# A forward transform whose columns are first copied, channel by channel, by GpSimd

## The chip, the cores and the metric

The kernel runs as one program on the 8 cores of a Trainium2 chip, in one launch. Each core writes its own eighth of the output (8 of 64 images). The metric is the device time in microseconds of the slowest core.

## What is computed

The input `x` has the shape (64, 64, 64, 32): depth, height h, width w and 32 channels, all float32. Four layers of the form `x = x + conv(groupnorm(x))` follow one another. The first is a spectral convolution over all three axes; it is the one that the change touches:

```python
def _gn(v, G=16, eps=1e-5):
    g = v.reshape(B_, H_, W_, G, C_ // G)
    m = jnp.mean(g, axis=(1, 2, 4), keepdims=True)
    s = jnp.var(g, axis=(1, 2, 4), keepdims=True)
    return ((g - m) / jnp.sqrt(s + eps)).reshape(v.shape)

# layer 0
X = jnp.fft.rfftn(x, s=(127, 127, 127), axes=(0, 1, 2), norm='ortho')
oc1 = jnp.einsum('dhwi,iodhw->dhwo', X[:16, :16, :16, :], w1)    # and three more corners of the spectrum
y = jnp.fft.irfftn(out_ft, s=(127, 127, 127), axes=(0, 1, 2), norm='ortho')[:64, :64, :64, :]

x = x + _L0_conv_ref(_gn(x), w1r, w1i, ..., w4r, w4i)    # spectral, 3 axes
x = x + _L1_conv_ref(_gn(x), grid, W)                    # splines per channel
x = x + _L2_conv_ref(_gn(x), W, b)                       # binarised 3x3 convolution
x = x + _L3_conv_ref(_gn(x), W)                          # spectral, 2 axes
```

The spectral weights of layer 0 are 128 MiB. Since the transform runs over the depth, every core needs all 64 images and all these weights.

## The kernel before

The kernel has three phases. `phase_forward` (L233) transforms all of `x` over h and w and takes the statistics of the group norm. `phase_depth` (L506) transforms over the depth, multiplies with the weights and goes back over the depth for the core's own images. `phase_images` (L950) does the rest of layer 0 and layers 1 to 3 on the core's own images; the change does not touch it.

**The forward phase** works on 32 pairs of images (`NP`). A pair is 128 partitions (h and the two depths) by `ROW` = 2,048 elements (w and c, the channel innermost), 1 MB. Six buffers `X` (L244) hold pairs: they are the halves of three 16 KB tiles that later hold weights, namely `once[1]`, `w_buf[4]` and `once[0]`.

For each pair n:

- SP (L278) loads it (`load`, L279) once `used` (L282) says that the pair six before has been read: by all three banks of `over_h` (`s_h`) and by the statistics (`s_bn`). SP also loads weights in this loop: 12 pieces of half-tiles (`PIECE_AT`, L261), which are half-tiles 0, 1 and 2, one piece after every second pair up to 23.
- TensorE's `over_h` (L426) does the transform over h. Its stationary operand is the image itself: `xi[:, 2 * g + c2]`, the 64 columns w of one channel, which lie 32 elements (128 bytes) apart. The moving operand is the table `fh` with 68 columns. The two channels of a group use the two halves of the array's columns (`tile_position` 0 and 64). The 16 groups are spread over three PSUM banks (`BANKS`: 6, 5 and 5 groups). In the profile each of the 32 matmuls of a pair is two matmul instructions and two weight loads, so a pair has 64 of each at L437.
- ScalarE's `keep_rows` (L313) copies each bank to `rows`, TensorE's `over_w` (L441, L448) does the transform over w, and ScalarE's `keep_turned` (L322) copies its second half to `turn`.
- VectorE does `statistics` (L350, eight `bn_stats` at L355) of pair s and then `spectra` (L358, two operations at L365) of pair s - 1. In batches of eight pairs it turns the statistics into means and variances (`deviations`, `variances`).
- GpSimd (L340) only sets two constants and, at the end, computes the reciprocal root at L346, for which it waits for VectorE.

After the loop TensorE transposes the spectra in 32 chunks (`turn_chunk`, L469, L476), and ScalarE and VectorE write them back (`put_back`, L270, at L311 and L274). On TensorE the order of a step is `over_h` bank 0 of pair s, `over_w` of pair s - 1, then `over_h` banks 1 and 2 of pair s (L483 to L498).

**The weights.** There are 64 half-tiles of 2 MB. `Layer0` (L184) holds seven of them at first (`FIRST`): five in the ring `w_buf` and two in `once`. `RING, EARLY = 5, 4` names the tile of the ring, `w_buf[EARLY]`, that holds pairs during the forward phase. After SP's loop (L302) half-tile 3 is loaded with no further wait, and half-tiles 4, 5 and 6 after pairs 27, 29 and 31 have been used, since their tiles held `X[2:4]`, `X[4:6]` and `X[0:2]`.

**The depth phase.** GpSimd and VectorE normalise the spectra (`normalise`, L552; operations at L555, L562 and L565), TensorE transforms (`transform`, L709, L720) and forms the products with the weights (`products`, L726, L746), VectorE sums them. SP's loop (L591) refills a tile of the ring as soon as the products of the half-tile in it are done (L593, issue at L222).

The waits in `used` before the change are these:

```python
            def used(n):
                sp.wait_ge(s_h, len(BANKS) * (n + 1))
                sp.wait_ge(st.s_bn, n + 1)
```

Of the kernel before, what the change touches and what calls it, by code (L numbers as in the profile page):

```python
# [16 lines left out]
ACT = mybir.ActivationFunctionType  # L17
AX_X = mybir.AxisListType.X

D = H = W = 64  # L20
C = 32
G = 16
PAIR = 2
NP = D // PAIR
# [13 lines left out]
ROW = W * C  # L38
# [145 lines left out]
class Layer0:  # L184


    RING, EARLY = 5, 4
    FIRST = RING + 2
    PIECES = 4

# [42 lines left out]
def phase_forward(nc, x, consts, l0):  # L233
# [5 lines left out]
    with ExitStack() as ctx:  # L239
        pl = Places(nc, ctx, "A")  # L240
        BUFS = 6

        last, (once, turned) = l0.w_buf[l0.EARLY], l0.once
        X = [tile[:, half * ROW:(half + 1) * ROW] for tile in (turned, last, once) for half in range(2)]  # L244
        rows = [pl.sb(f"rows{p}", [128, G, 2, KHP * PAIR]) for p in range(2)]
        turn = [pl.sb(f"turn{p}", [128, 8 * KHP * PAIR]) for p in range(2)]
        fh = pl.sb("fh", [128, 2 * PAIR * KHP])
# [6 lines left out]
        warm = pl.sb("warm", [128, 512], BF16)  # L254
        x_in = [pl.sem(f"x_in{p}") for p in range(BUFS)]
        s_h, s_rows, s_w, s_turn, s_z = pl.sem("h"), pl.sem("rows"), pl.sem("w"), pl.sem("turn"), pl.sem("z")
        s_t, s_back = pl.sem("t"), {e: pl.sem(f"back_{e}") for e in ("act", "dve")}
        xv = x.rearrange("(n d) h w c -> n h d (w c)", d=PAIR)
        block = ctx.enter_context(nc.Block())
        BANKS = [(0, 6), (6, 11), (11, 16)]  # L260
# [5 lines left out]
        RING = [*P_h, *P_z[0], *P_z[1]]  # L266
# [10 lines left out]
        @block.sync  # L277
        def _(sp):  # L278
            def load(s):  # L279
                sp.dma_start(X[s % BUFS], xv[s]).then_inc(x_in[s % BUFS], 16)  # L280

            def used(n):  # L282
                sp.wait_ge(s_h, len(BANKS) * (n + 1))
                sp.wait_ge(st.s_bn, n + 1)

            load(0)
            sp.dma_start(fh[:], consts["fh0"]).then_inc(s_const, 16)
            load(1)
            sp.dma_start(fw[:], consts["fw0"]).then_inc(s_const, 16)
            load(2)  # L290
            for dst, name in ((st.avg, "avg0"), (st.mine, "mine0"), (ident, "ident")):
                sp.dma_start(dst[:], consts[name]).then_inc(s_stat_in, 16)
            for s in range(3, BUFS):
                load(s)
            for dst, name in ((l0.fd, "fd0"), (l0.ed, "ed0"), (l0.diag, "diag8"), (l0.box, "box0")):
                sp.dma_start(dst[:], consts[name]).then_inc(l0.tables_in, 16)
            for s in range(NP - BUFS):
                used(s)
                load(s + BUFS)
                if s in PIECE_AT:  # L300
                    l0.load_piece(sp, *PIECE_AT[s])
            for half, n in ((l0.EARLY - 1, None), (l0.EARLY, NP - 5), (l0.RING, NP - 3), (l0.RING + 1, NP - 1)):  # L302
                if n is not None:
                    used(n)
                for piece in range(l0.PIECES):
                    l0.load_piece(sp, half, piece)

# [32 lines left out]
        @block.gpsimd  # L340
        def _(pool):
            pool.memset(warm[:], 1.0).then_inc(s_warm, 1)
            pool.memset(st.mhalf[:], -0.5).then_inc(st.s_mh, 1)
            pool.wait_ge(st.s_mh, 1)
            pool.wait_ge(st.s_ve, 1)
            pool.tensor_tensor(l0.rstd[:], st.ve[:], st.mhalf[:], ALU.pow).then_inc(st.s_root, 1)  # L346

        @block.vector
        def _(dve):
            def statistics(s):  # L350

                dve.wait_ge(x_in[s % BUFS], 16 * (s // BUFS + 1))
                by_group = X[s % BUFS].rearrange("p (w a b c) -> p w a c b", a=G // 2, b=2, c=2)
                for pair in range(G // 2):
# [64 lines left out]
        @block.tensor  # L419
        def _(pe):  # L420
            def keep_warm(times):

                for n in range(times):
                    pe.matmul(P_z[1][1][:, :], warm[:, 0:128], warm[:, :], start=True, stop=True)

            def over_h(n, b):  # L426

                if b == 0:
                    pe.wait_ge(x_in[n % BUFS], 16 * (n // BUFS + 1))
                if n >= 1:  # L430
                    pe.wait_ge(s_rows, len(BANKS) * (n - 1) + b + 1)
                lo, hi = BANKS[b]
                width = 2 * PAIR * KHP
                xi = X[n % BUFS].rearrange("p (w c) -> p c w", c=C)
                for g in range(lo, hi):
                    for c2 in range(2):
                        ins = pe.matmul(P_h[b][c2 * 64:c2 * 64 + 64, (g - lo) * width:(g - lo + 1) * width],  # L437
                                        xi[:, 2 * g + c2], fh[:, :], start=True, stop=True, tile_position=(0, c2 * 64))
                ins.then_inc(s_h, 1)

            def over_w(n):  # L441

                pe.wait_ge(s_rows, len(BANKS) * (n + 1))
                if n >= 2:
                    pe.wait_ge(s_z, 2 * (n - 1))
                for ri in range(2):
                    for half in range(2):
                        ins = pe.matmul(P_z[n % 2][ri][half * 64:half * 64 + 64, 0:FULL], fw[:, ri],  # L448
                                        rows[n % 2][:, half * 8:half * 8 + 8, ri], start=True, stop=True,
                                        tile_position=(0, half * 64))  # L450
                ins.then_inc(s_w, 1)

            def means(q):

                pe.wait_ge(st.s_bn, st.BATCH * (q + 1))
                if q >= 1:
                    pe.wait_ge(st.s_own, 2 * q)
                    pe.wait_ge(st.s_dev, q)
                pe.matmul(st.p_mean, st.avg[:, :], st.batch(q).rearrange("p n a s -> p (n a) s")[:, :, 1::3],
                          start=True, stop=True).then_inc(st.s_pmean, 1)  # L460

            def spreads(q):

                pe.wait_ge(st.s_squares, q + 1)
                pe.wait_ge(st.s_own, 2 * q + 1)
                pe.matmul(st.p_var, st.avg[:, :], st.squares[:].rearrange("p n g -> p (n g)"),
                          start=True, stop=True).then_inc(st.s_pvar, 1)

            def turn_chunk(c):  # L469

                j, quad = divmod(c, 2)
                if c >= len(RING):
                    before = c - len(RING)
                    pe.wait_ge(s_back[("act", "dve")[before % 2]], before // 2 + 1)
                for g in range(4):
                    ins = pe.transpose(RING[c % len(RING)][:, g * 128:g * 128 + 128],  # L476
                                       by_pair[:, j, 4 * quad + g].rearrange("p s d -> p (s d)"), ident[:, :])
                ins.then_inc(s_t, 1)

            pe.wait_ge(s_warm, 1)  # L480
            keep_warm(39)
            pe.wait_ge(s_const, 32)
            for s in range(NP + 1):  # L483
                if s < NP:
                    over_h(s, 0)
                if s == 1:
                    pe.wait_ge(s_stat_in, 48)
                if s in MEAN_AT:
                    means(MEAN_AT[s])
                if s in VAR_AT:  # L490
                    spreads(VAR_AT[s])
                if s == NP:
                    means(3)
                if s >= 1:
                    over_w(s - 1)
                if s < NP:
                    over_h(s, 1)
                    over_h(s, 2)  # L498
            pe.wait_ge(s_z, 2 * NP)
            for c in range(CHUNKS):  # L500
                turn_chunk(c)
                if c == 1:
                    spreads(3)
# [446 lines left out]
def phase_images(nc, x, keep, conv3_w, images_dram, spectra3_dram, mixed_dram, out):  # L950

    with ExitStack() as ctx:
# [6 lines left out]
        four = pl.sb("four", [128, 4, ROW])  # L959
        X = [four[:, p] for p in range(2)]  # L960

# [169 lines left out]
        def load_images(eng, i, images):  # L1131

            for d2 in images:
                eng.dma_start(IM[i % 2][d2 * 64:d2 * 64 + 64], images_dram[:, i * PAIR + d2].rearrange("g r e f -> g (r e) f")
                              ).then_inc(im_in[i % 2], 16)
# [62 lines left out]
        def _(sp):  # L1198
            def load(i):
# [3 lines left out]
                if i > 0:  # L1203
                    load_images(sp, i, (0, 1))
                sp.dma_start(X[i % 2], xv[i]).then_inc(x_in[i % 2], 16)

# [834 lines left out]
```

## Time and profile before

| what | us |
|---|---|
| median of 2 runs, slowest core | 877.61 (876.36 to 878.86) |
| the profiled execution, its own time | 881.42 |
| span of its slowest core (core 6) | 879.6 |
| spans of its eight cores | 867.1 to 879.6 |
| TensorE, VectorE, ScalarE, GpSimd busy | 681.3, 543.5, 267.9, 167.0 |
| DMA | 211.30 MB, mean 240 GB/s |

The rows below are of core 6 in the profiled execution, in microseconds from the start of its span unless marked otherwise. Engines are PE (TensorE's matmuls), PEld (its weight loads, which run beside the matmuls), DVE (VectorE), ACT (ScalarE), POOL (GpSimd) and SPq (SyncE's queue, which issues DMAs). A row of a group names line, engine and operation, output<-input with shapes and the number of instructions; after the first bar stand the busy time and the mean nanoseconds of one, after the second the idle time of the engine just before them and what ended it. Busy time of a pipelined engine is the union of its instructions, so 1,408 matmuls of 285 ns each can be busy for 90.8 us.

### The profile page before, as it was taken

The numbers are of one execution on the slowest core, as the hardware profiler recorded it, in microseconds if no ns is written. First come the engines' busy times: TensorE is split into PE (matmuls) and PEld (weight loads), VectorE is DVE, ScalarE is ACT, GpSimd is POOL, SyncE is SP. The second block draws the span as 40 slices with busy tenths as digits, with TensorE's granted clock in tenths as the row PEclk, the third lists the DMA queues.
The fourth block names the chain that finished last, engine by engine and source line by source line (L and its number), as shares of the span: only waits on it lengthen the run. The fifth ranks groups of instructions, "written<-read, shape, count | busy, mean of one in ns | idle before, by whom it ended". The sixth has DMA issues, their size and how long they took to land. (4 is left out here: it accounts for less than half of the span.)

```text
span 879.6 us, 20697 instructions; the slowest of 8 cores (867.1 to 879.6 us)
## 1 busy us (share of the span) xinstructions
PE 681.3 (77%) x8927; PEld 474.2 (54%) x8927; DVE 543.5 (62%) x1092; ACT 267.9 (30%) x431; POOL 167.0 (19%) x204
## 2 busy tenths in 40 slices
PE   8999999977965576676656567556799999889667
PEld 5999999864633243443433344235235443457566
DVE  1877676697963458656455567326788697744214
ACT  1333333342310111111011111002777577743111
POOL 0000000069699700000000000003432224110000
PEclk9999999988986788877787887668899999999798
DMA  8987777616999999999999999936574417443453
GB/s 260 340 270 285 266 266 271 240 48 209 326 307 314 349 338 343 344 342 334 330 343 339 340 339 337 316 85 166 138 209 101 136 33 184 135 138 79 117 147 145
DMA packets 46999, 211.30 MB, mean 240 GB/s; under 512 B 16488, under 2 KB 27080, under 8 KB 33468
## 3 DMA queue, kind: packets, MB, share of 16 engines
q1 hardware_dynamic: 39462, 199.83, 69.6%
q0 software_dynamic: 2528, 6.25, 2.6%
q10 hardware_dynamic: 4918, 3.89, 1.5%
q8 instruction: 71, 1.16, 0.5%
q14 instruction: 20, 0.16, 0.1%
HBM read 183.22 MB, written 9.44 MB: 219 GB/s over the span
## 5 line engine op out<-in xcount | busy, mean ns | idle before, releaser
L746 PE MATMUL B_pm<-L_w,B_sz 128*32 128x256 f32 x1984 | 169.6, 502 | 123.4 <-DMA L_w<-in_L_conv_w 119.4
L746 PEld LDWEIGHTS B_pm<-L_w,B_sz 128*32 128x32 f32 x1984 | 76.6, 138 | 200.2 <-issue 90.5
L665 DVE TENSOR_TENSOR B_cross<-B_pm,L_diag 128x1024 f32<-128x1024 f32 x63 | 77.2, 1225 | 125.4 <-PE B_pm L746 124.0
L632 ACT ACTIVATE B_sz<-B_pd 32x256 f32<-32x256 f32 x128 | 47.9, 374 | 226.5 <-PE B_pd L720 223.7
L437 PEld LDWEIGHTS A_ph<-A_fh,L_once 128*64 128x64 f32 x1408 | 91.9, 220 | 3.4 <-DMA A_fw<-table_fw 1.9
L437 PE MATMUL A_ph<-A_fh,L_once 128*64 128x68 f32 x1408 | 90.8, 285 | 1.4 <-DMA A_fw<-table_fw 1.4
L670 DVE TENSOR_REDUCE B_r<-B_cross 128x128 f32<-128x1024 f32 x63 | 76.9, 1220 | 2.2
L311 ACT ACTIVATE A_rows<-A_ph 128x340 f32<-128x340 f32 (+1 forms) x96 | 45.4, 473 | 94.7 <-PE A_ph L437 94.7
L355 DVE BATCH_NORM_STATS2 A_bn<-L_once 128x6 f32<-128x256 f32 x176 | 59.3, 410 | 17.8 <-DMA A_ident<-table_ident 17.8
L720 PEld LDWEIGHTS B_pd<-L_fd,L_modes 64*128 64x128 f32 x512 | 57.5, 308 | 15.3 <-issue 15.3
L1349 ACT ACTIVATE C_square<-C_wk,K_shut 128x2048 f32<-128x2048 f32 x32 | 63.1, 1994 | 7.3 <-DVE C_wk L1498 7.3
L1734 PE MATMUL C_pu<-C_square,K_cb 128*32 128x512 f32 x384 | 54.6, 639 | 13.6 <-DVE C_ub L1511 11.2
L720 PE MATMUL B_pd<-L_fd,L_modes 64*128 64x128 f32 x512 | 60.6, 391 | 5.4 <-DVE L_modes L565 5.4
L700 DVE COPY B_sz<-B_pd 32x256 f32<-32x256 f32 x120 | 50.8, 423 | 17.9 <-PE B_pd L720 14.6
L548 POOL DMA_DIRECT2D K_im<-B_y x2 | 1.4, 678 | 277.6 <-ACT B_y L632 277.6
L1741 PE MATMUL C_pf<-C_square,K_ca 128*32 128x512 f32 x384 | 52.3, 613 | 0.0
L365 DVE TENSOR_TENSOR L_modes<-A_pz,A_turn 128x256 f32<-128x256 f32 x64 | 24.4, 425 | 41.1 <-ACT A_turn L311 41.1
L1498 DVE TENSOR_SCALAR C_wk<-C_copies,K_low,K_high 128x2048 f32<-128x2048 f32 x32 | 43.9, 1400 | 0.0
L562 POOL TENSOR_TENSOR L_modes<-L_modes,B_part 128x256 f32<-128x256 f32 x60 | 43.3, 742 | 2.3
L437 PEld LDWEIGHTS A_ph<-A_fh,L_w 128*64 128x64 f32 x640 | 41.9, 219 | 0.9
L632 ACT ACTIVATE B_y<-B_py 128x128 f32<-128x128 f32 x32 | 8.9, 277 | 108.8 <-PE B_py L760 108.4
L437 PE MATMUL A_ph<-A_fh,L_w 128*64 128x68 f32 x640 | 41.5, 284 | 0.0
(193 smaller groups left out, 942.5 us busy)
## 6 DMA issues: line engine op xcount, KB each, us to landing
L_w<-in_L_conv_w SPq DMA_DIRECT2D x56, 2048.0 KB, 27.7
L_once<-in_x SPq DMA_DIRECT2D x22, 1024.0 KB, 7.2
L_w<-in_x SPq DMA_DIRECT2D x10, 1024.0 KB, 8.0
L_w<-in_L_conv_w SPq DMA_DIRECT2D x20, 512.0 KB, 8.7
C_copies<-C_xt SPq DMA_DIRECT2D x40, 128.0 KB, 4.1
L_once<-in_L_conv_w SPq DMA_DIRECT2D x8, 512.0 KB, 7.1
C_four<-in_x_own SPq DMA_DIRECT2D x4, 1024.0 KB, 10.7
C_copies<-in_L_conv_W SPq DMA_DIRECT2D x2, 2048.0 KB, 11.6
```

The source lines that it names most:

```text
L311: return act.activation(dst, src, ACT.Copy)
L355: ins = dve.bn_stats(st.bn[:, s, pair, :], by_group[:, :, pair])
L437: ins = pe.matmul(P_h[b][c2 * 64:c2 * 64 + 64, (g - lo) * width:(g - lo + 1) * width], xi[:, 2 * g + c2], fh[:, :], start=True, stop=True, ...
L632: return act.activation(dst, src, ACT.Copy)
L665: dve.tensor_tensor(cross[:], P_m[half][:, :].rearrange("p (n b) -> p n b", b=8), l0.diag[:].unsqueeze(1).broadcast_to([128, 128, 8]), ALU ...
L670: dve.tensor_reduce(R[t % 2][:, 2 * half:2 * half + 2].rearrange("p k s o -> p (k s o)"), cross[:], AX_X, ALU.add).then_inc(s_r, 1)
L700: operands(dve, lambda d, s: dve.tensor_copy(d, s), 1, t // 2 + 1)
L720: ins = pe.matmul(P_d[:, kg * 128:kg * 128 + 128], by_depth[rows, 4 * quad:4 * quad + 4, :, :, :, kw, ri] .rearrange("p j a c g -> p (j a ...
L746: ins = pe.matmul(P_m[half][kg * 32:kg * 32 + 32, at:at + 256], SZ[kw % 2][:, 2 * half + k2, hh * 4 + kg, 2 * s:2 * s + 2] .rearrange("p r ...
L1349: act.activation(QK[n % 4], WK[n % 3], ACT.Square, bias=shut[:, n % KG:n % KG + 1]).then_inc(s_q, 1)
L1734: ins = pe.matmul(PU[w4 * C:w4 * C + C, :], CB[:, g], QK[n % 4][:, w4 * 512:w4 * 512 + 512], start=(g == 0), stop=(g == KG - 1), tile_posi ...
L1741: ins = pe.matmul(PF[w4 * C:w4 * C + C, :], CA[:, g], QK[n % 4][:, w4 * 512:w4 * 512 + 512], start=(g == 0), stop=(g == KG - 1), tile_posi ...
```

## The change

GpSimd gets a loop over the 32 pairs. For each pair it waits until the pair has landed, and then copies it in three instructions, one for each bank, from the order (w, c) to the order (c, w) in a buffer `XN`: an instruction reads the channels of its groups, for each channel 64 elements that lie 128 bytes apart, and writes them side by side. `XN` is a double buffer, the two halves of the tile `once[1]`; from the third pair on a bank's copy waits until `over_h` has read that bank of the pair two before. `over_h` waits for the copy of its bank (`s_order`) instead of the load, and takes its stationary operand from `XN`. The statistics still read `X`. SP's `used` waits for the copies in place of the matmuls.

Since `once[1]` is taken, the six buffers `X` move to `once[0]`, `w_buf[3]` and `w_buf[4]`. `EARLY` is 3. SP's loop is unchanged: it loads half-tiles 0 to 2. Half-tile 3 now waits for pair 27, 4 for pair 29, 5 for pair 31, and 6 for all banks of `over_h`.

```diff
-    RING, EARLY = 5, 4
+    RING, EARLY = 5, 3
...
-        last, (once, turned) = l0.w_buf[l0.EARLY], l0.once
-        X = [tile[:, half * ROW:(half + 1) * ROW] for tile in (turned, last, once) for half in range(2)]
+        early, last, (once, ordered) = l0.w_buf[l0.EARLY], l0.w_buf[l0.EARLY + 1], l0.once
+        X = [tile[:, half * ROW:(half + 1) * ROW] for tile in (once, early, last) for half in range(2)]
+        XN = [ordered[:, half * ROW:(half + 1) * ROW].rearrange("p (c w) -> p c w", c=C) for half in range(2)]
...
+        s_order = pl.sem("order")
...
             def used(n):
-                sp.wait_ge(s_h, len(BANKS) * (n + 1))
+                sp.wait_ge(s_order, len(BANKS) * (n + 1))
                 sp.wait_ge(st.s_bn, n + 1)
...
-            for half, n in ((l0.EARLY - 1, None), (l0.EARLY, NP - 5), (l0.RING, NP - 3), (l0.RING + 1, NP - 1)):
+            for half, n in ((l0.EARLY, NP - 5), (l0.EARLY + 1, NP - 3), (l0.RING, NP - 1), (l0.RING + 1, None)):
                 if n is not None:
                     used(n)
+                else:
+                    sp.wait_ge(s_h, len(BANKS) * NP)
                 for piece in range(l0.PIECES):
                     l0.load_piece(sp, half, piece)
...
             pool.memset(st.mhalf[:], -0.5).then_inc(st.s_mh, 1)
+            for n in range(NP):
+                pool.wait_ge(x_in[n % BUFS], 16 * (n // BUFS + 1))
+                by_channel = X[n % BUFS].rearrange("p (w c) -> p c w", c=C)
+                for b, (lo, hi) in enumerate(BANKS):
+                    if n >= 2:
+                        pool.wait_ge(s_h, len(BANKS) * (n - 2) + b + 1)
+                    pool.tensor_copy(XN[n % 2][:, 2 * lo:2 * hi], by_channel[:, 2 * lo:2 * hi]).then_inc(s_order, 1)
...
             def over_h(n, b):
 
-                if b == 0:
-                    pe.wait_ge(x_in[n % BUFS], 16 * (n // BUFS + 1))
+                pe.wait_ge(s_order, len(BANKS) * n + b + 1)
                 if n >= 1:
                     pe.wait_ge(s_rows, len(BANKS) * (n - 1) + b + 1)
                 lo, hi = BANKS[b]
                 width = 2 * PAIR * KHP
-                xi = X[n % BUFS].rearrange("p (w c) -> p c w", c=C)
                 for g in range(lo, hi):
                     for c2 in range(2):
                         ins = pe.matmul(P_h[b][c2 * 64:c2 * 64 + 64, (g - lo) * width:(g - lo + 1) * width],
-                                        xi[:, 2 * g + c2], fh[:, :], start=True, stop=True, tile_position=(0, c2 * 64))
+                                        XN[n % 2][:, 2 * g + c2], fh[:, :], start=True, stop=True, tile_position=(0, c2 * 64))
                 ins.then_inc(s_h, 1)
```

## Rows read from the trace of the kernel before

**Rows 1.** The page's slices: 40 equal parts of the span, 22 us each.

```profile
PE   8999999977965576676656567556799999889667
...
GB/s 260 340 270 285 266 266 271 240 48 209 326 307 314 349 338 343 344 342 334 330 343 339 340 339 337 316 85 166 138 209 101 136 33 184 135 138 79 117 147 145
```

**Rows 2.** Stretches: length; PE, PEld, DVE, ACT, POOL busy; granted clock, DMA share, GB/s.

```profile
60.00:80.00 20.00, 20.00 (x297) 18.85 (x295) 14.80 (x46) 7.28 (x16) 0.00 (x0) 1.00 0.69 253
180.00:190.00 10.00, 8.05 (x74) 7.81 (x72) 8.39 (x13) 5.98 (x10) 3.95 (x3) 1.00 0.00 0
190.00:196.00 6.00, 2.53 (x22) 2.56 (x24) 5.54 (x6) 0.00 (x0) 5.92 (x5) 0.54 0.01 3
300.00:350.00 50.00, 32.26 (x336) 19.43 (x336) 31.71 (x48) 7.09 (x20) 3.21 (x5) 0.80 1.00 340
```

**Rows 3.** Instruction groups: the products of the depth phase.

```profile
L746 PE MATMUL B_pm<-L_w,B_sz 128*32 128x256 f32 x1984 | 169.6, 502 | 123.4 <-DMA L_w<-in_L_conv_w 119.4
```

**Rows 4.** Order of time: start, length, engine, line, operation, count, [idle before <-releaser].

```profile
157.30 1.13 PE L448 MATMUL A_pz<-A_rows,A_fw 128*64 128x272 f32 x8
157.99 4.16 PEld L437 LDWEIGHTS A_ph<-A_fh,L_once 128*64 128x64 f32 x64
158.22 4.07 PE L437 MATMUL A_ph<-A_fh,L_once 128*64 128x68 f32 x64
...
159.63 2.70 DVE L355 BATCH_NORM_STATS2 A_bn<-L_once 128x6 f32<-128x256 f32 x8
...
161.99 0.73 PEld L448 LDWEIGHTS A_pz<-A_rows,A_fw 128*64 128x64 f32 x8
162.06 1.14 PE L448 MATMUL A_pz<-A_rows,A_fw 128*64 128x272 f32 x8
...
166.87 1.14 PE L448 MATMUL A_pz<-A_rows,A_fw 128*64 128x272 f32 x8
...
172.62 0.76 DVE L365 TENSOR_TENSOR L_modes<-A_pz,A_turn 128x256 f32<-128x256 f32 x2 [0.57 <-ACT A_turn L311]
...
203.98 0.33 SPq L222 DMA_DIRECT2D L_w<-in_L_conv_w  x1
```

**Rows 5.** Instruction groups: TensorE's matmuls and weight loads at L437 and L1698.

```profile
L437 PEld LDWEIGHTS A_ph<-A_fh,L_once 128*64 128x64 f32 x1408 | 91.9, 220 | 3.4 <-DMA A_fw<-table_fw 1.9
L437 PE MATMUL A_ph<-A_fh,L_once 128*64 128x68 f32 x1408 | 90.8, 285 | 1.4 <-DMA A_fw<-table_fw 1.4
...
L1698 PE MATMUL C_pb<-K_fh,C_x 128*64 128x64 f32 x512 | 16.5, 223 | 1.1 <-ACT C_x L1341 1.1
...
L1698 PEld LDWEIGHTS C_pb<-K_fh,C_x 128*64 128x64 f32 x512 | 15.5, 138 | 5.3 <-issue 4.0 <-ACT C_x L1341 1.3
```

**Rows 6.** GpSimd: instruction groups of the whole trace, and one row of its order.

```profile
L562 POOL TENSOR_TENSOR L_modes<-L_modes,B_part 128x256 f32<-128x256 f32 x60 | 43.3, 742 | 2.3
L565 POOL TENSOR_TENSOR L_modes<-L_modes,L_rstd 128x512 f32<-128x512 f32 x30 | 35.5, 1184 | 2.4
...
L555 POOL TENSOR_TENSOR B_part<-L_mean,L_box 128x256 f32<-128x256 f32 x30 | 19.7, 657 | 6.0 <-POOLq L239 6.0
...
L620 POOL MEMSET B_sz<- 128x2048 f32 x1 | 1.8, 1803 | 0.0
...
L342 POOL MEMSET A_warm<- 128x512 bf16 x1 | 0.5, 524 | 0.3 <-POOLq L2013 0.3
...
177.66 5.45 POOL L346 TENSOR_TENSOR L_rstd<-A_ve,A_mhalf 128x32 f32<-128x32 f32 x1 [176.33 <-DVE A_ve L413]
```

**Rows 7.** DMA issues (KB each, median us to landing) and SP's longest wait, to 220 us.

```profile
L_once<-in_x SPq DMA_DIRECT2D x22, 1024.0 KB, 7.2
...
L_w<-in_L_conv_w SPq DMA_DIRECT2D x20, 512.0 KB, 8.7
...
SPq L280 <- PE A_ph L437: 76.1, 24, 4.0
```

## The prediction

> **What bounds the kernel now.** I read the page's slices first. TensorE is 90% busy or more in the first eight of 40 slices (176 us), where the DMA moves some 270 GB/s; then comes one slice with 48 GB/s, and after it a long run of slices near 340 GB/s [rows 1]. So there are two stages with two limits. The table of stretches says it finer: in the forward stage TensorE is busy all the time and its weight-load side 94%, at a granted clock of 1.00, with DMA at 253 GB/s; from 180 to 196 us DMA moves next to nothing; from 300 to 350 us DMA is full at 340 GB/s and TensorE is busy 65% [rows 2]. The instruction groups confirm the second stage: the products at L746 wait 119.4 us for weights [rows 3].
>
> The order of time at the end of the stage shows the hand-over. The last `spectra` of the forward stage runs at 172.62 for 0.76 us, so the forward stage ends at 173.4 us; the first refill of the ring of weight buffers (L222) is issued at 203.98, when the first products are done, and from there DMA is the bound [rows 2, 4]. Between the two lie the 32 chunks of transposes, the normalisation and the first transform, 30.6 us that no DMA limits. So a microsecond saved in the forward stage moves the DMA-bound stretch one microsecond earlier, and the end with it, as long as the seven first half-tiles are there.
>
> Inside the forward stage a pair takes 4.80 us: 64 matmuls of `over_h` (4.07) and eight of `over_w`, and the pattern comes back after 4.76 and 4.81 us (L448 at 157.30, 162.06, 166.87) [rows 4]. The weight-load side has 4.16 + 0.73 = 4.89 us of spans in it, so it is the full one [rows 4]. It loads 64 columns per matmul, each 128 bytes from the next; the mean load takes 220 ns, and 1,408 of the stage's 2,048 matmuls keep TensorE for 90.8 us, 64 ns each [rows 5]. L1698, in a later stage, is the same form with the columns side by side: 128x64 loads, 64 columns moved instead of 68, two column groups. There a load takes 138 ns and 512 matmuls keep TensorE for 16.5 us, 32 ns each [rows 5].
>
> **The change part by part.**
> TensorE: 64 matmuls at 32.2 ns, times 68/64 for the wider moving operand, is 2.19 us; `over_w` stays at 4.80 - 4.07 = 0.73. A pair then needs 2.9 us of TensorE in place of 4.8. The bound from the other side is no gain, 4.8, if the step of 128 bytes is not what makes the loads slow; I take 2.9, as L1698 differs in little else (one slice serves two matmuls in a row, but is loaded for each [rows 5]).
>
> VectorE: untouched. 2.70 for the statistics and 0.76 for the spectra, 3.46 us, make with the batch work of the statistics some 3.65 us per pair: VectorE is busy 14.80 of 20 us in a stretch of 4.2 pairs, 3.55 each [rows 2, 4]. ScalarE is busy 7.28 of the 20 us, no limit [rows 2].
>
> DMA: 32 loads of 1,024 KB and, in the loop, 12 pieces of 512 KB are 39.8 MB [rows 7]; at the 340 GB/s of the full stretch [rows 2] 117 us, so the last pair cannot land before about 120 us, and in the first 24 pairs DMA asks for 3.85 us a pair. This is a floor for the forward stage: 120 + one copy and a drain of 4 us = 128.
>
> GpSimd: this is the new term, and no row shows a copy. It is 2,048 elements a partition and pair, in three instructions, read one element at a time with a step of 128 bytes. GpSimd has nothing else to do before 177.66 us, where its power instruction starts, and that waits for VectorE [rows 6]. Bounds: two memsets, 512 elements in 524 ns and 2,048 in 1,803, give 0.83 ns per element and 0.10 us fixed, so 2.0 us a pair as the lower end. Two-input operations of the next stage give 442 ns for 256 elements more (742 to 1,184), 1.73 ns per element and 0.30 us fixed [rows 6]. They read runs of two elements at that same step, so they hold 128 address steps per 256 elements. If the whole price is one of steps, it is 3.45 ns each, and the copy with its 2,048 steps takes 7.1 + 0.9 = 8.0 us: the upper end. What speaks against that end: L555 reads no such step and still takes 657 ns for 256 elements, only 85 less than L562, so the 128 steps, read and written, cost 0.66 ns each. I take the memset's 0.83 plus this 0.66, 1.5 ns per element: 3.07 us, plus three times 0.10 to 0.30, is 3.4 to 4.0 us. The two-input price for all elements gives 3.8 to 4.4. I take 4.0 us. It is then GpSimd that sets the pace, just above DMA (3.85) and VectorE (3.65), and TensorE waits a quarter of the time.
>
> A rule of the Trainium skill speaks against this change: GPSIMD Engine Reference, section 7 (Performance pitfalls for Q7 kernels), says that reads whose step is over 8 bytes cost about 2.9 cycles an element instead of 1.9. At the 1.2 GHz of its section 1 that is an estimate of 4.95 us a pair before fixed costs, and the sum below would come to 884 to 903 us. The small difference of L562 and L555 [rows 6] agrees less well with it; no row settles it.
>
> Waits: the first copy starts when the first pair lands, about 8 us by the median landing of 7.2 us [rows 7]; TensorE starts at 13.67 because of a table, so the start costs nothing while two pairs can be copied before. Copy n waits for `over_h` of n - 2 bank by bank; TensorE is faster, so it does not bite. Behind the waiting copies on GpSimd is only the power instruction. The x buffers now come free after the copy, not after the matmul: SP waits less than its 76.1 us on L437 [rows 7].
>
> Three early half-tiles: the fourth (2 MB) moves behind pair 27. Four half-tiles, 8.4 MB, then follow the last pairs, 25 us at 340 GB/s. With pair 27 copied at about 124 us they are in at 150, some 17 us before the first products could ask for them. The empty DMA between the stages [rows 2, 4] hides this edit; without that cover it would cost up to 6 us for the half-tile moved.
>
> Sum: with T us per pair on GpSimd the forward stage ends at 8 + 32 T + 4 (the last matmuls, evacuations and spectra), which for T = 4.0 is 140 us, 33.4 less than 173.4. The profiled execution took 881.4 us around a span of 879.6, so it comes to 720 + 32 T = 848; the median of the runs is 3.8 lower, which gives **844 us**.
>
> **The rivals.**
> A, slower: the copy pays by address step. Place: GpSimd in each of the 32 pairs. Halfway between my 1.5 and the 3.45 ns per step, 2.47 ns, it takes 5.1 + 0.6 = 5.7 us, and the time is 716 + 32 x 5.7 = 898 us; at 3.45 it is 971. It decides from T = 4.8, where GpSimd is no faster than TensorE was, and is over 2% slower from T = 5.6 on. For it: one element per step is just what no row has. Against: the 85 ns of L562 over L555 [rows 6].
>
> B, TensorE doesn't gain: either dense loads are not what makes L1698 fast, and 4.8 us stay (878 us), or its waits cost it the clock. Where TensorE was busy 2.53 of 6 us the granted clock was 0.54, and 0.80 where it was busy 65% [rows 2]. At the lower level (1.2 GHz) 2.9 us become 5.8, which for a whole stage would be 902 us; but then TensorE has no idle left, as in the stage of today at 1.00, so it cannot stay there. For the whole stage I hold neither likely.
>
> C, the copy is middling, T from 4.5 to 5.0: 860 to 876 us.
>
> D, the copy is so fast that DMA takes over: the stage ends at 128 us, and the time is 836 - 4 = 832 us. It is the lower edge of my forecast, as 4.0 and 3.85 are near each other.
>
> **How the numbers follow.** The forecast with D (T up to 4.5, 832 to 860 us) has 0.62; A 0.25, of which 0.13 lies over 895 us; B 0.05; C 0.08. A measurement of this kernel can tell about 2% from no change, that is, under 860.1 (T under 4.5) and over 895.2 (T over 5.6). So faster 0.62, same 0.12 + 0.05 + 0.08 = 0.25, slower 0.13. The range is 833 to 900: D at the lower end, A's own time at the upper one, with about 0.1 left out above and a little below. The likeliest case alone has 833 to 860.
>
> **What would show it.** Right: L437 at 32 to 35 ns per matmul and weight loads of about 138 ns; copies of 1.1 to 1.5 us; TensorE waiting for GpSimd in the forward stage; the last L365 near 140 us; the first refill of the ring some 30.6 us after it; the stretch from there to the end as long as before. Wrong: copies of together over 4.5 us a pair; L437 still at 64 ns; DMA busy between the end of the forward stage and the first products, which would mean that the half-tiles come late; or a stage after the first that is longer than before.

## The result, and the profile after

The changed kernel takes 864.19 us (median of 11 runs, 860.75 to 876.11) against 878.61 us before (10 runs). The ratio is 0.985, with an interval of 0.981 to 0.988. Run once more beside the experiments it was 864.75 against 880.88, 0.981 (0.975 to 0.986). It gained some 15 us; 34 were forecast. The ratio lies within the 2% that the prediction counted as no change, though the interval is clear of 1. The medians hold all timed executions; the ratios leave out those in which the cores of one die ran some per cent longer at a lower granted clock, such as the one of 876.11 us. The profiled execution took 863.22 us, with a span of 861.4 on core 4.

The page's slices of the changed kernel (21.5 us each, to be read against [rows 1]):

```profile
PE   8759878867846665666675566647799999889867
...
POOL 5998988296999200000000000005412224110000
PEclk9987999869967677878677888668899999999988
...
GB/s 261 321 344 270 317 333 206 242 88 312 296 314 346 332 334 343 341 341 338 339 345 342 335 340 342 253 118 172 134 218 99 99 73 149 149 129 81 120 151 146
```

TensorE now has gaps, GpSimd is busy nearly throughout the stage, and the slice of empty DMA comes at 172 us instead of 176. The gain is thus in the forward stage, as forecast, but it is short. Groups of the stage (busy us, mean ns | idle before), against [rows 5]:

```profile
L446 PE MATMUL A_ph<-A_fh,L_once 128*64 128x68 f32 x2048 | 77.4, 231 | 20.5 <-issue 13.3
L446 PEld LDWEIGHTS A_ph<-A_fh,L_once 128*64 128x64 f32 x2048 | 73.8, 144 | 30.0 <-issue 15.1
```

GpSimd's copies, by shape:

```profile
L354 POOL COPY L_once<-L_w 128x640 f32<-128x640 f32 x40 | 52.0, 1336 | 3.5 <-PE A_ph L446 3.4
...
L354 POOL COPY L_once<-L_w 128x768 f32<-128x768 f32 x20 | 30.9, 1547 | 1.5 <-DMA L_w<-in_x 1.2 <-PE A_ph L446 0.2
L354 POOL COPY L_once<-L_once 128x640 f32<-128x640 f32 x24 | 30.7, 1315 | 4.7 <-PE A_ph L446 4.6
...
L354 POOL COPY L_once<-L_once 128x768 f32<-128x768 f32 x12 | 18.5, 1543 | 8.4 <-DMA L_once<-in_x 7.1 <-PE A_ph L446 1.2
```

The 2,048 matmuls keep TensorE for 77 us, 2.4 a pair, instead of some 132; the forecast was 2.19 a pair. The copies keep GpSimd for 132.1 us, 4.13 a pair, where 4.0 were forecast. Both prices came out near the forecast. What was not foreseen stands in the order of time from 47 us on:

```profile
47.15 10.48 POOL L354 COPY L_once<-L_w 128x640 f32<-128x640 f32 x8
...
51.07 0.32 DVE L390 TENSOR_TENSOR A_dev<-A_bn,A_pstat 128x128 f32<-128x128 f32 x1
51.30 0.28 DVE L382 TENSOR_TENSOR A_own_mean<-A_pstat,A_mine 128x128 f32<-128x128 f32 x1
...
51.50 11.49 DVE L394 SCALAR_TENSOR_TENSOR A_dev<-A_dev 128x128 f32<-128x128 f32 x1
...
57.55 5.29 POOL L354 COPY L_once<-L_once 128x768 f32<-128x768 f32 x4
63.02 0.33 DVE L396 TENSOR_TENSOR A_squares<-A_dev,A_bn 128x128 f32<-128x128 f32 x1
63.26 2.71 DVE L366 BATCH_NORM_STATS2 A_bn<-L_w 128x6 f32<-128x256 f32 x8
63.40 0.80 PE L475 MATMUL A_pstat<-A_squares,A_avg 128*128 128x128 f32 x2 [6.61 <-DVE A_squares L396]
...
67.42 2.64 POOL L354 COPY L_once<-L_once 128x640 f32<-128x640 f32 x2 [4.59 <-PE A_ph L446]
```

L394 is the square of the deviations on VectorE: 128 elements a partition, both inputs in SBUF. It takes 0.28 us where GpSimd is quiet, and here 11.49. L390 and L382, each with one input in PSUM, run beside the same copies in 0.3 us. L394 ends at 62.99, just after GpSimd's unbroken run of copies ends at 62.84. That run ended because GpSimd's two buffers were full: TensorE waited for L396 behind L394 (L475, 6.61 us) and freed none. The first L394 takes 11.0 to 11.6 us on all eight cores, the second 1.1 to 8.0, the third 0.5 to 1.0; in the sum a core spends 16.2 us in its four L394, of which some 15 are waits.

Not every wait lasts that long. The third batch, on the same core:

```profile
128.82 10.83 POOL L354 COPY L_once<-L_w 128x640 f32<-128x640 f32 x8 [1.25 <-PE A_ph L446]
...
129.81 0.52 DVE L394 SCALAR_TENSOR_TENSOR A_dev<-A_dev 128x128 f32<-128x128 f32 x1
130.37 1.33 DVE L396 TENSOR_TENSOR A_squares<-A_dev,A_bn 128x128 f32<-128x128 f32 x1
```

Here L394 and L396, which also has two inputs in SBUF, end while eight copies follow one another without a gap: L394 just after the first of them, L396 just after the second. In the first three batches of all eight cores, each of the 24 L394 ends 0.15 us after the end of a copy. In 14 cases this is the last copy before GpSimd has a gap, in 9 the copy that was under way although the next follows at once, and in one the fourth of seven. Which of these it will be, the runs don't explain.

The stretches (length; busy PE, PEld, DVE, ACT, POOL; clock, DMA), against [rows 2]:

```profile
40.00:60.00 20.00, 14.21 (x300) 11.11 (x294) 18.14 (x31) 7.78 (x17) 20.00 (x16) 0.98 0.99 340
60.00:80.00 20.00, 14.77 (x268) 12.43 (x270) 19.96 (x54) 6.30 (x14) 15.41 (x13) 0.71 0.81 270
...
120.00:140.00 20.00, 16.72 (x361) 14.17 (x359) 15.68 (x46) 8.65 (x20) 17.09 (x14) 0.91 0.61 220
...
150.00:160.00 10.00, 7.70 (x42) 6.15 (x43) 5.51 (x15) 2.00 (x4) 0.00 (x0) 0.66 1.00 312
...
180.00:190.00 10.00, 6.84 (x62) 4.56 (x62) 7.45 (x12) 2.99 (x8) 9.53 (x13) 0.55 0.11 26
```

A busy VectorE in the stretch from 40 us is 31 instructions instead of some 45: it is counted busy while it waits. DMA is full at first and then too is let down (220 GB/s at 120 us). SP, which issues the loads, now waits for VectorE's statistics (36.9 us before, the longest 6.8) and hardly for the copies. Its waits to 160 us (total, times, longest), against [rows 7]:

```profile
SPq L286 <- DVE A_bn L366: 105.4, 29, 14.9
SPq L282 <- POOL L_once L354: 2.8, 6, 0.7
```

The last spectra and the first refill, against [rows 4]:

```profile
154.10 0.76 DVE L376 TENSOR_TENSOR L_modes<-A_pz,A_turn 128x256 f32<-128x256 f32 x2 [1.43 <-ACT A_turn L315]
...
187.24 7.62 SPq L222 DMA_DIRECT2D L_w<-in_L_conv_w  x3
```

In the mean of the eight cores the last spectra instruction starts at 152.7 us (172.1 before), the first refill at 185.2 (203.2), and the span is 855.4 (874.8). The stage gives 19.4 us, the refill keeps 18.0 of them, the span 19.4. The medians differ by only 14.4 us: the trace before was taken from an execution 2.8 us above its median, the one after from an execution 1.0 below, and the rest is that the slowest core counts.

### The profile page after: what moved, and what is told of

The parts are those of the page before. It is cut to its first block and busy times, and to the rows that moved or that the text cites. A ratio compares the mean times of both kernels' runs of the same rounds, so it can differ in the third digit from the quotient of the medians.

```text
span 861.4 us, 20885 instructions; the slowest of 8 cores (851.1 to 861.4 us)
## 1 busy us (share of the span) xinstructions
PE 633.5 (74%) x8927; PEld 417.9 (49%) x8927; DVE 556.8 (65%) x1092; ACT 267.7 (31%) x431; POOL 295.0 (34%) x300
## 5 line engine op out<-in xcount | busy, mean ns | idle before, releaser
L755 PE MATMUL B_pm<-L_w,B_sz 128*32 128x256 f32 x1984 | 167.1, 496 | 126.9 <-DMA L_w<-in_L_conv_w 123.7
L446 PE MATMUL A_ph<-A_fh,L_once 128*64 128x68 f32 x2048 | 77.4, 231 | 20.5 <-issue 13.3
L446 PEld LDWEIGHTS A_ph<-A_fh,L_once 128*64 128x64 f32 x2048 | 73.8, 144 | 30.0 <-issue 15.1
L354 POOL COPY L_once<-L_w 128x640 f32<-128x640 f32 (+1 forms) x60 | 80.7, 1407 | 5.0 <-PE A_ph L446 3.6
L729 PEld LDWEIGHTS B_pd<-L_fd,L_modes 64*128 64x128 f32 x512 | 57.4, 308 | 16.2 <-issue 16.2
L709 DVE COPY B_sz<-B_pd 32x256 f32<-32x256 f32 x120 | 50.8, 423 | 17.7 <-PE B_pd L729 14.4
L366 DVE BATCH_NORM_STATS2 A_bn<-L_w 128x6 f32<-128x256 f32 x160 | 54.0, 410 | 0.0
L354 POOL COPY L_once<-L_once 128x640 f32<-128x640 f32 (+1 forms) x36 | 48.2, 1391 | 13.0 <-DMA L_once<-in_x 7.1
L366 DVE BATCH_NORM_STATS2 A_bn<-L_once 128x6 f32<-128x256 f32 x96 | 32.3, 411 | 16.9 <-DMA A_ident<-table_ident 16.9
```

What stands on the lines that cost most here:

```text
L354: pool.tensor_copy(XN[n % 2][:, 2 * lo:2 * hi], by_channel[:, 2 * lo:2 * hi]).then_inc(s_order, 1)
L366: ins = dve.bn_stats(st.bn[:, s, pair, :], by_group[:, :, pair])
L729: ins = pe.matmul(P_d[:, kg * 128:kg * 128 + 128], by_depth[rows, 4 * quad:4 * quad + 4, :, :, :, kw, ri] .rearrange("p j a c g -> p (j a ...
L755: ins = pe.matmul(P_m[half][kg * 32:kg * 32 + 32, at:at + 256], SZ[kw % 2][:, 2 * half + k2, hh * 4 + kg, 2 * s:2 * s + 2] .rearrange("p r ...
```

## The experiments

"Stage" is the start of the last spectra instruction, in the mean of eight cores; ratios are to the kernel before, on the same chip. It took 880.88 us beside c1 and e1 to e3, 879.87 beside e4 to e7, and 879.16 beside e8 to e11.

| run | stage, us | time, us | ratio (interval) |
|---|---|---|---|
| before | 172.1 | 878.61 | |
| the changed kernel | 152.7 | 864.19 | 0.985 (0.981 to 0.988) |
| c1, once more | 154.7 | 864.75 | 0.981 (0.975 to 0.986) |
| e1, squares on ScalarE | 148.4 | 858.58 | 0.975 (0.972 to 0.978) |
| e2, GpSimd pauses | 147.6 | 859.37 | 0.977 (0.972 to 0.981) |
| e3, two-input operation three times | 156.1 | 868.15 | one run |
| e4, dense loads, no copies | 140.8 | 848.07 | 0.965 (0.962 to 0.969) |
| e5, copies made and unused | 172.1 | 882.58 | 1.004 (1.002 to 1.006) |
| e6, three early half-tiles alone | 172.2 | 879.29 | 0.998 (0.995 to 1.002) |
| e7, ScalarE shares the copies | 148.8 | 858.31 | 0.976 (0.970 to 0.982) |
| e10, as e4, weights after the loop | 135.6 | 841.72 | 0.957 (0.955 to 0.959) |
| e9, as e1, weights after the loop | 144.2 | 855.98 | 0.973 (0.971 to 0.975) |
| e8, as e7, weights after the loop | 144.7 | 855.58 | 0.974 (0.972 to 0.976) |
| e11, changed kernel, weights after the loop | 158.8 | 870.14 | 0.990 (0.988 to 0.991) |

**c1.** No edit.

> The changed kernel once more, as the reference for its neighbours on the same chip. The same theory for all: 0.985 of the kernel before, the first scalar_tensor_tensor of VectorE (two SBUF inputs) again some 11 us long on every core.

The ratio fits. The long L394 moved: on cores 0, 4 and 6 the first one takes 1.28, 6.27 and 9.12 us, and the second 10.74, 9.85 and 8.98. How long it waits varies from run to run, so this part of the expectation was too narrow.

**e1.** The two operations with two SBUF inputs are gone from VectorE (shortened; semaphores left out):

```diff
-    dve.scalar_tensor_tensor(st.dev2[:], st.dev[:], float(2 * W), st.dev[:], ALU.mult, ALU.mult)
-    dve.tensor_tensor(wide[2], wide[1], ours[:, :, 2::3], ALU.add)
+    act.activation(st.dev2[:], st.dev[:], ACT.Square, scale=float(2 * W) ** 0.5)
...
-    pe.matmul(st.p_var, st.avg[:, :], st.squares[:]..., start=True, stop=True)
+    pe.matmul(st.p_var, st.avg[:, :], st.dev2[:]..., start=True, stop=False)
+    pe.matmul(st.p_var, st.avg[:, :], st.batch(q)...[:, :, 2::3], start=False, stop=True)
```

> The squares of the deviations are taken by ScalarE, and the sum that followed on VectorE is made by a second matmul into the same bank, so that VectorE has no operation with two SBUF inputs in the forward stage. Theory L (such an operation waits for as long as GpSimd's copies follow each other): no VectorE instruction over 3 us in the stage, its last spectra at 141 to 145 us instead of 154.9, the ratio to the kernel before 0.968 to 0.975, 10 to 14 us better than the changed kernel. Rival M (the long instruction is a symptom: memory or the copies set the pace, and the stage would be as long without it): last spectra within 3 us of 154.9, ratio 0.982 to 0.988.

Six us better than its neighbour c1 (single times 857.9 to 861.0 us against 860.7 to 868.6); the stage is 4.3 to 6.3 us shorter, and no VectorE instruction takes over 0.5 us in it. That is L's direction, not M's, but half of its size: 148.4 instead of 141 to 145. Something else takes 4 us; e9 below shows what.

**e2.** All operations as in the changed kernel; GpSimd waits at three places:

```diff
             for n in range(NP):
+                if n in (11, 19, 27):
+                    pool.wait_ge(st.s_squares, n // st.BATCH)
```

> Same operations as the changed kernel, but GpSimd waits before the copies of pairs 11, 19 and 27 until the sums of squares of the batch are done. Theory L: the first scalar_tensor_tensor takes under 5 us (the rest of the copies under way) instead of 11.5, the last spectra come at 143 to 148 us, ratio 0.970 to 0.978. Rival R (the instruction is slow by itself in this kernel, for its operands or its place): it still takes 11 us, and the pause makes the kernel slower, ratio 0.99 or more.

The same instruction (L396 here), on core 0, in the order of time:

```profile
50.02 1.14 DVE L396 SCALAR_TENSOR_TENSOR A_dev<-A_dev 128x128 f32<-128x128 f32 x1
82.81 0.63 DVE L396 SCALAR_TENSOR_TENSOR A_dev<-A_dev 128x128 f32<-128x128 f32 x1
120.04 0.29 DVE L396 SCALAR_TENSOR_TENSOR A_dev<-A_dev 128x128 f32<-128x128 f32 x1
143.97 0.28 DVE L396 SCALAR_TENSOR_TENSOR A_dev<-A_dev 128x128 f32<-128x128 f32 x1
```

On the other cores it takes at most 2.4 us. R falls: operands and place are the same, and the instruction is short once GpSimd stops. Making GpSimd wait shortened the stage on every core (145.5 to 149.9 us, against 150.6 to 160.9 in c1); the time is 5 us less than c1's, with intervals of the ratio that overlap.

**e3.** `for again in range(3):` around that operation.

> The two-input operation of each batch is issued three times instead of once, same output. Alone such an operation takes 0.28 us, so rivals M and R expect 8 x 0.28 = 2.2 us or less more. Theory L: in the first batch the first one already waits until GpSimd has no copy left, so the other two run free at 0.28; in the second and third batch the repeats can wait for further copies of 1.3 to 1.5 us each, together 3 to 15 us more in the stage. This run is the weaker test.

The three together, on core 4:

```profile
50.24 12.07 DVE L395 SCALAR_TENSOR_TENSOR A_dev<-A_dev 128x128 f32<-128x128 f32 x3
89.40 10.18 DVE L395 SCALAR_TENSOR_TENSOR A_dev<-A_dev 128x128 f32<-128x128 f32 x3
130.28 3.59 DVE L395 SCALAR_TENSOR_TENSOR A_dev<-A_dev 128x128 f32<-128x128 f32 x3
154.58 0.94 DVE L395 SCALAR_TENSOR_TENSOR A_dev<-A_dev 128x128 f32<-128x128 f32 x3
```

The stage is 1.4 to 3.4 us longer, hardly above the 2.2 that M allows; the time of one run settles nothing. What the run does show is that the operation waits each time it meets copies: in the third batch the three take 3.6 us (0.8, 1.3 and 1.4), where in the fourth, with GpSimd quiet, they take 0.94. There each wait lasts to the end of one copy, not to the end of the run of copies.

**e4.** One line in the kernel before:

```diff
-                xi = X[n % BUFS].rearrange("p (w c) -> p c w", c=C)
+                xi = X[n % BUFS].rearrange("p (c w) -> p c w", c=C)
```

> The kernel before with one edit: over_h takes 64 neighbouring columns of the pair instead of 64 columns 128 bytes apart, with no copy by GpSimd. It leaves out the sorting by channel, so that it transforms the wrong elements; its time is that of side-by-side weight loads alone. Theory S (the step of the weight loads is what cost 4.8 us a pair): matmuls of over_h at 32 to 34 ns, the stage then bound by DMA and VectorE, last spectra at 128 to 138 us, ratio 0.950 to 0.965. Rival (loads no faster): 4.8 us a pair, ratio 1.00.

S holds: 64 matmuls in 2.06 us instead of 4.07. But without any copy the stage still lasts to 140.8 us, where my floor was 128. A stretch of this run:

```profile
60.00:80.00 20.00, 15.30 (x362) 13.27 (x358) 18.44 (x57) 9.34 (x21) 0.00 (x0) 1.00 1.01 344
...
120.00:140.00 20.00, 17.18 (x386) 14.14 (x382) 18.87 (x60) 9.84 (x22) 0.00 (x0) 1.00 1.00 338
```

DMA is full to the end of the stage, and a pair takes 16.1 us from issue to landing (median), where [rows 7] have 7.2.

**e5.** `over_h` reads `X` as before, and SP waits for `s_h` again; the copies stay.

> The changed kernel, but over_h still reads the pair itself with the step of 128 bytes, and SP frees the pair after over_h; GpSimd's copies are made and waited for, and unused. It is the price of the copies without their gain. Theory L: TensorE sets 4.8 us a pair, the copies take 4.1 of it, so GpSimd pauses 0.7 us in each pair and the two-input operation waits at most for one pair's copies, 4 us; the ratio is 1.000 to 1.012. If the copies also slow other VectorE or TensorE work (rival P), the statistics take over 2.75 us or the matmuls over 66 ns, and the ratio is over 1.015.

L394 takes 1.01 to 1.06 us in the first three batches and 0.28 in the last; statistics and matmuls are as before. The copies alone cost 0.4%. The first batch on core 0:

```profile
60.11 2.59 POOL L354 COPY L_once<-L_w 128x640 f32<-128x640 f32 x2 [1.16 <-PE A_ph L446]
...
60.54 1.01 DVE L394 SCALAR_TENSOR_TENSOR A_dev<-A_dev 128x128 f32<-128x128 f32 x1
61.59 1.31 DVE L396 TENSOR_TENSOR A_squares<-A_dev,A_bn 128x128 f32<-128x128 f32 x1
```

GpSimd does pause in every pair, but L394 does not need the pause: it ends at 61.55, after the first of two copies that follow each other without a gap.

**e6.** The layout and `EARLY = 3` alone.

> The kernel before with the layout of the changed one (three early half-tiles, pairs in once[0], w_buf[3] and w_buf[4]) and nothing else. My theory: DMA is empty between the stages, so this costs nothing, ratio 0.997 to 1.003. Rival: the half-tiles come late and hold the first products, some 6 us, ratio 1.007.

No cost, as forecast.

**e7.** e1, and ScalarE copies bank 2 of pair s + 1 at the end of its step s.

> The version with the squares on ScalarE, and ScalarE also copies the third bank of each pair (640 of 2,048 elements), so that GpSimd has 2.8 us a pair. If GpSimd's 4.1 us a pair still sets the pace there, the last spectra come 3 to 8 us earlier than in that version, down to the floor of VectorE and DMA at 130 to 137 us, ratio 0.955 to 0.968. If VectorE or DMA already sets it, or ScalarE's strided copy takes over 1.5 us, no gain or a loss.

No gain over e1. ScalarE's copy of 640 elements takes 1.36 us, as long as GpSimd's. On core 0 VectorE waits 27.0 us for ScalarE's `keep_turned`; that this comes from ScalarE's own wait for a pair in front of `keep_rows` is my reading, and e8 does not bear it out.

**e10, e9, e8, e11.** In all four SP issues the 12 pieces after its loop:

```diff
                 load(s + BUFS)
-                if s in PIECE_AT:
-                    l0.load_piece(sp, *PIECE_AT[s])
+            for half in range(3):
+                for piece in range(l0.PIECES):
+                    l0.load_piece(sp, half, piece)
```

> The dense loads without copies (wrong elements, as before), and the 12 weight pieces issued after SP's loop instead of inside it. Theory F (DMA, full to 141 us in that run, set its stage, since weights and pairs share it): a pair then asks for 3.1 us of DMA, VectorE's 3.3 to 3.5 us sets the pace, the last spectra come at 128 to 133 us instead of 141, DMA is no longer full in the loop, ratio 0.952 to 0.960. Rival (latency of the chain over engines or TensorE's clock set it): last spectra at 138 us or later, ratio 0.963 or more.

> Squares on ScalarE, and the weight pieces after the loop. Now only GpSimd's 4.1 us a pair are left as a bound: 8 + 32 x 4.1 + 4 = 143 us for the last spectra, against 148 with the pieces in the loop; ratio 0.966 to 0.973. If weights in the loop cost nothing, 148 and 0.975 as before.

> Squares and the third bank's copies on ScalarE, and the weight pieces after the loop. If the waits for pairs were what held this form back (its ScalarE waits for a pair in front of work that others wait for), the last spectra come at 130 to 138 us and the ratio is 0.955 to 0.966, the best of the correct kernels. If ScalarE's 1.36 us per copy is what holds it back, it is no better than 0.970.

> The changed kernel with the weight pieces after the loop and nothing else. Theory L keeps the wait of the two-input operation, theory F takes the sharing of DMA away: last spectra some 4 us before the changed kernel's 150 to 156, ratio 0.975 to 0.983. If the copies then run more closely behind one another, the two-input operation waits longer, and nothing is gained.

e10 confirms F in direction: 5.2 us less stage, 6 us less time, DMA down to 279 GB/s in one stretch; the 128 to 133 us were not reached. What is left fits VectorE, which starts late. Its first statistics, in the kernel before as in all runs, come at 16 to 18 us, though the first pair lands at about 8:

```profile
17.79 4.34 DVE L355 BATCH_NORM_STATS2 A_bn<-L_once 128x6 f32<-128x256 f32 x13 [17.79 <-DMA A_ident<-table_ident]
```

`dve.wait_ge(s_stat_in, 48)` holds them until three tables are in, of which `ident` is the last. In e10 VectorE is then busy for 110 to 111 of the 116 to 122 us up to its last spectra, so that its own bound is some 17 + 111 = 128 us. No run starts it earlier.

e9 lies at 144.2 us, close to the 143 us of 8 + 32 x 4.1 + 4, and it is with e8 the fastest of the kernels that leave nothing out: 23 us under the kernel before. Its ratio is only 0.002 below e1's, which the intervals don't tell apart; its stage is 4.2 us shorter, so the weights in the loop were what took 4 us in e1. e8 gains nothing over it, so sharing the copies with ScalarE is no remedy in this form. e11 is the telling one. The same edit that helps e1's stage lengthens that of the changed kernel to 158.8 us, and its ratio is 0.990 against 0.981 and 0.985, some 4 to 8 us worse. From e9, which ran beside it, it differs by e1's edit alone: the two-input operations cost 14.6 us of stage and 14 us of time here, with intervals far apart. Two or all three of the waits are long (L395 in this kernel), in the sum 24.6 us a core. Core 7:

```profile
52.45 9.45 DVE L395 SCALAR_TENSOR_TENSOR A_dev<-A_dev 128x128 f32<-128x128 f32 x1
88.96 9.57 DVE L395 SCALAR_TENSOR_TENSOR A_dev<-A_dev 128x128 f32<-128x128 f32 x1
125.60 9.48 DVE L395 SCALAR_TENSOR_TENSOR A_dev<-A_dev 128x128 f32<-128x128 f32 x1
158.14 0.28 DVE L395 SCALAR_TENSOR_TENSOR A_dev<-A_dev 128x128 f32<-128x128 f32 x1
```

That GpSimd, with the pairs in time, no longer pauses is my reading of why the waits grew; the four cores with a long third wait end their stage only 1 us later than the others (159.3 and 158.3). Part of the loss may be TensorE's clock: between 60 and 140 us it was granted 0.68 to 0.81 on core 4, against 0.93 to 1.00 on core 0 of e9. No run separates the two. My expectation named this as the case in which nothing is gained; it became a loss.

## Why the prediction was off

- **What bounds the kernel, and that the gain passes through.** Right in the main. The stage's microseconds arrive in the time nearly one for one: 31.3 become 32 in e4, 36.5 become 37 in e10. In e9 27.9 become 23: its cores' spans lie between 834.5 and 855.3 us, and the slowest counts. In the changed kernel it took 32.5 us from the last spectra to the refill instead of 31.1, with a granted clock of 0.66 and 0.55 in stretches there.
- **TensorE, 2.9 us a pair.** Right: in e4 the 64 matmuls take 2.06 us at full clock (2.19 in the sum).
- **GpSimd, 4.0 us.** Nearly right: 4.13, of which 32 pairs make 4 us of stage. The two shapes give (1547 - 1336) / 128 = 1.65 ns per element and 0.28 us fixed, where I had put together 1.5 and 0.1 to 0.3. Rival A did not occur. The rule of the Trainium skill (GPSIMD Engine Reference, section 7, Performance pitfalls for Q7 kernels) has 2.9 cycles an element, an estimate of 2.4 ns at 1.2 GHz; the trace does not agree, as 1.65 ns are 2.0 cycles, and the measurement decides.
- **VectorE, "untouched".** This is the step that failed. Its instructions are untouched, its time is not. Operations with two inputs in SBUF wait for GpSimd's copies: e1 removes the operations, e2 the overlap, and either gives 4 to 7 us of stage back; with the weights after the loop it is 14.6 (e11 against e9). I had costed the batch work at its old duration, and listed what waits behind GpSimd's copies on GpSimd only. I also compared paces (3.65 us a pair against 4.0) and gave VectorE no start: it begins at some 17 us and has 113 us of work before, so its own bound is 130 us, 14 under GpSimd's 144. The 15 us of waits use that up. In the changed kernel VectorE is working or waiting for a copy in 124 to 131 of the 133 to 141 us between its first statistics and its last spectra, and it sets the end of the stage.
- **Waits.** "It does not bite" held for TensorE's pace, not for its waits: GpSimd stood 4.59 us for `over_h` while TensorE stood 6.61 us for L396. SP does wait less for the pairs to be read (2.8 us for the copies, 76.1 for the matmuls before), but 105.4 us for VectorE's statistics instead.
- **DMA, a floor of 128 us.** Missed in size. I divided bytes by the full rate, but the pairs share DMA with weights issued just ahead of and behind them, so each lands late. e4 shows 140.8. Moving the weights behind the loop takes 4.2 us off e1 and 5.2 off e4. The rest of e4's distance from 128 is, as far as e10's trace tells, VectorE's late start and what it still waits. The rows could have told the first part, as I now read them: with three rates within 10% of one another (4.0, 3.85, 3.65 us a pair) the queue is seldom empty, and the landing time of 7.2 us belongs to a queue with room (16.1 in e4).
- **The early half-tiles cost nothing.** Right (e6).

The sum: about 139.5 forecast for the start of the last spectra, + 4 for the copies' size = 144, which e9 shows; + 4 for the weights in the loop = 148, which e1 shows; + 4 to 6 for the waits of the two-input operations = 152.7 to 154.7. The last two depend on their order: without the weights in the loop the waits cost 14.6. Of the forecast 34 us 28 are left in e9's stage and 19 in the changed kernel's. The time lies in rival C's interval (860 to 876 us), but not by its mechanism, as the copies were no slower than 4.13 us. That it lies there is chance. Rival B did not occur as a cause, though the clock fell to 0.71 in the stretch of the long wait.

What stays open: why one wait lasts to the end of a copy and another to the end of nine, and why e9's cores split in two groups (stage at 141 to 142.5 us and at 146 to 147).

## What to carry to other kernels

Before giving GpSimd a long, dense run of work on SBUF, list every VectorE operation of the same stretch that reads two SBUF tensors, and move it (one input from PSUM, another engine) or give GpSimd a wait around it. Count on a wait of up to the whole unbroken run, not of one instruction; what keeps GpSimd supplied can make it worse, as in e11. Give each engine its start as well as its pace: here VectorE stood until 17 us for tables that its first work does not read. And read a busy engine's instruction count beside its busy time: 18.14 us with 31 instructions is a wait.

## What the runs showed of the hardware that I had not expected

- A VectorE operation of 0.28 us with two SBUF inputs took up to 11.6 us beside GpSimd copies of 1.3 to 1.5 us. It ended 0.15 us after a copy each time: of 24 in the changed kernel 14 ended only after the last copy before a gap, up to nine copies on, and nine after the copy under way, although the next followed without a gap. The Trainium skill (SBUF — State Buffer, section "Who interferes with whom") says that such an operation contends with a GpSimd instruction that reads SBUF, since its second input comes through the shared read interface, and that one with at most one SBUF input, outside the 2-port modes, does not. The trace agrees: L390 and L382 kept their 0.3 us. By that rule the prediction should have had this rival.
- ScalarE and GpSimd need about the same time (1.36 and 1.34 us) for 640 elements read at a step of 128 bytes.
